# The third group of transposed probabilities moves between the two heads of the second query projection

**Trace summary.** The page is one execution under the profiler, slowest core; times in us unless marked ns, Lnnn a source line. Parts: engine busy times, 40 slices in busy tenths (PEclk is TensorE's granted clock), DMA queues, the critical chain, the costliest instruction groups (busy, mean ns, idle before and its releaser), DMA issues.

```text
span 1107.1 us, 18196 instructions
## 1 busy us (share of the span) xinstructions
PE 986.6 (89%) x5894; PEld 861.1 (78%) x5894; DVE 805.6 (73%) x1785; ACT 414.1 (37%) x1025; POOL 451.7 (41%) x633
## 2 busy tenths in 40 slices
PE   5899958999993889999998999999899999999876
PEld 4677736777773788888887888888788898888755
DVE  5767886656659867777775877777677777777676
ACT  5133354333324333333332333334233433333553
POOL 6965163111106643433433333433343343475452
PEclk9999969999996999999999999999999999999898
DMA  9410101111103001011011011011010010011002
GB/s 349 152 64 36 58 1 58 58 58 57 67 1 144 11 1 58 1 39 59 1 40 60 1 39 58 1 38 59 2 39 18 41 39 1 30 55 33 1 1 76
DMA packets 12046, 52.71 MB, mean 48 GB/s; under 512 B 1712, under 2 KB 2096, under 8 KB 8880
## 3 DMA queue, kind: packets, MB, share of 16 engines
q1 hardware_dynamic: 11952, 51.47, 13.0%
HBM read 49.37 MB, written 2.10 MB: 46 GB/s over the span
## 4 chain that ended last, share of the span: by engine, by line
PE 67%; DVE 18%; issue 8%; POOL 4%; ACT 2%; DMA 0%; DVEq 0%; ACTq 0%; SPq 0%; POOLq 0%
PE bank L1172 16%; PE bank L1174 16%; PE bank L1173 15%; PE bank L1277 5%; PE bank L1278 5%; DVE q_by_sin L1026 3%; PE bank L1440 2%; PE bank L1400 2%; PE bank L1283 2%; PE bank L1284 2%; DVE pT_lo L1030 2%; DVE q_by_cos L1021 2%; DVE stats L796 2%; DVE stats L811 1%; DVE xn_lo L832 1%
## 5 line engine op out<-in xcount | busy, mean ns | idle before, releaser
L598 POOL TENSOR_SCALAR probs<-probs,row_inv 128x128 f32<-128x128 f32 (+1 forms) x256 | 104.9, 433 | 140.0 <-DVE row_inv L1145 140.0
L557 POOL TENSOR_TENSOR qT<-q_by_cos,q_by_sin 128x512 f32<-128x512 f32 x64 | 82.5, 1290 | 194.8 <-DVE q_by_sin L1026 194.8
L736 ACT ACTIVATE probs<-probs,neg_max 128x128 f32<-128x128 f32 (+1 forms) x256 | 113.6, 445 | 97.5 <-DVE neg_max L1055 97.5
L1021 DVE TENSOR_TENSOR q_by_cos<-bank,cos_sin_T 128x512 f32<-128x512 f32 x64 | 44.2, 691 | 108.7 <-PE bank L1174 107.2
L1400 PE MATMUL bank<-ident,probs 128*128 128x128 f32 x384 | 60.8, 284 | 34.8 <-DVE pT_lo L1030 27.1
L1026 DVE TENSOR_TENSOR q_by_sin<-bank,cos_sin_T 64x512 f32<-64x512 f32 x128 | 88.2, 689 | 4.0
L722 ACT ACTIVATE pT_hi<-bank 128x512 fp32r<-128x512 f32 x96 | 57.2, 597 | 71.2 <-PE bank L1400 71.2
L1172 PE MATMUL bank<-xn_hi,qkv_odd_hi 128*128 128x256 f32 x256 | 74.7, 292 | 5.9 <-issue 5.9
L1047 DVE CUSTOM_DVE_ANT_0 probs<-bank,masks 128x128 f32<-128x128 f32 (+1 forms) x256 | 78.0, 351 | 1.5 <-PE bank L1440 0.5
L728 ACT ACTIVATE oT_hi<-bank 128x512 fp32r<-128x512 f32 x64 | 37.6, 588 | 109.7 <-PE bank L1174 109.6
L1400 PEld LDWEIGHTS bank<-ident,probs 128*128 128x128 f32 x384 | 44.4, 144 | 43.0 <-DVE pT_lo L1030 34.6
(11 more groups left out here) (182 smaller groups left out, 3308.5 us busy)
## 6 DMA issues: line engine op xcount, KB each, us to landing
f_raw<-f_w SPq DMA_DIRECT2D x14, 768.0 KB, 4.4
wo_raw<-a_wo SPq DMA_DIRECT2D x8, 1024.0 KB, 4.8
qkv_even_raw<-l_qkv SPq DMA_DIRECT2D x4, 1536.0 KB, 7.5
qkv_odd_raw<-l_qkv SPq DMA_DIRECT2D x4, 1536.0 KB, 6.7
lwo_even_raw<-l_wo SPq DMA_DIRECT2D x4, 1024.0 KB, 4.8
lwo_odd_raw<-l_wo SPq DMA_DIRECT2D x4, 1024.0 KB, 4.8
a_raw<-a_w SPq DMA_DIRECT2D x8, 320.0 KB, 3.1
x<-x_in SPq DMA_DIRECT2D x8, 256.0 KB, 4.5
```

The costliest lines, as they stand in the source:

```text
L557: nc.gpsimd.tensor_tensor(qT[:, b % 2, :, 2 * j:2 * j + 2, :].rearrange("p t h c -> p h t c"), q_by_cos[:].rearrange("p (h t c) -> p h t c ...
L598: nc.gpsimd.tensor_scalar(probs[:, c], probs[:, c], row_inv[:, j:j + 1], 1.0, ALU.mult, ALU.mult).then_inc(probs_set, 1)
L736: nc.scalar.activation(probs[:, c], probs[:, c], ACT.Exp, bias=neg_max[:, j:j + 1], scale=SCALE, accum_out=row_sum[:, j:j + 1]).then_inc(e ...
L1021: nc.vector.tensor_tensor(by_cos, q, cos_sin_T[:, 0, None, :].to_broadcast([P, G // 2, 2 * P]), ALU.mult).then_inc(q_cos, 1)
```

**Starting point.**

- median of 3 runs (lowest to highest): 1109.93 us (1104.72 to 1113.73)
- span of the profiled execution (its own time is not recorded apart from the span): 1107.1 us
- mean granted TensorE clock: 0.970 of full speed
- TensorE busy: 986.6 us (89%)
- VectorE busy: 805.6 us (73%)
- GpSimd busy: 451.7 us (41%)
- ScalarE busy: 414.1 us (37%)
- TensorE's share of the chain that ended last: 67%; VectorE 18%

**Computes.**

```python
q = _rope((x @ wq).reshape(B, S, N_Q_HEADS, HEAD_DIM), pos)
k = _rope((x @ wk).reshape(B, S, N_KV_HEADS, HEAD_DIM), pos)
v = (x @ wv).reshape(B, S, N_KV_HEADS, HEAD_DIM)
qg = q.reshape(B, S, N_KV_HEADS, G, HEAD_DIM)
scores = jnp.einsum('bqhgd,bshd->bhgqs', qg, k) * sm_scale
allowed = (j <= i) & (j > i - SLIDING_WINDOW)
attn = jax.nn.softmax(jnp.where(allowed, scores, neg), axis=-1)
out = jnp.einsum('bhgqs,bshd->bqhgd', attn, v).reshape(B, S, N_Q_HEADS * HEAD_DIM)
return out @ wo
```

**Change tried.** After the second group (`turn_p(1)`) the third group (`turn_p(2)`) is no longer issued at once. `project_q(1)` is given it as a callback, issues the 12 matmuls of its first head, then the four transposes, then the 12 matmuls of its second head. Where a slot has no projection, the third group stays where it was in the order. TensorE's wait for `q_sin` now comes ahead of the third group. The other engines' programs are as before.

```diff
-                def project_q(j):
+                def project_q(j, between=None):
...
                     for h in (0, 1):
+                        if h and between is not None:
+                            between()
                         for k in range(KT):
...
                 if third:
                     turn_p(1)
-                    turn_p(2)
                 if first:
                     pe.wait_ge(q_sin, 2 * u + 1)
-                    project_q(1)
+                    project_q(1, (lambda: turn_p(2)) if third else None)
+                elif third:
+                    turn_p(2)
```

**Estimate beforehand.** The prediction took TensorE to bound the attention stage. A net 0.9 us in each of 30 slots gives 27 us, less 2 us given back: 1109.9 - 25 = 1085 us, range 1078 to 1100 us.

**Outcome.** New time over old: 0.9715, so faster.

The changed kernel takes 1077.35 us as the median of 4 runs (1073.82 to 1080.75); the kernel before took 1107.33 us in 4 runs (1103.83 to 1113.73). The ratio is 0.9715, with a 95% interval of 0.9678 to 0.9752: about 2.8% faster, 30 us. The profiled execution took 1079.39 us and its span is 1077.6 us, at a mean granted clock of 0.965 (0.970 before).

The account below looks back on a forecast made before the run.

Parts of the forecast that it names:

- TensorE bounds this stage: Attention stage: TensorE sets the time, busy 93 to 96% over 100 us at a granted clock of 0.98 to 1.00.
- What the wait costs: Third group of transposes, waiting for the first group's pT_lo: 0.88 us goes wholly, plus about 0.1 us of drained pipeline.
- the drained pipeline: TensorE at the third group of transposes: about 0.1 us a slot saved along with the wait.
- The extra switch between projection and transposes: TensorE, second projection: one more switch adds 0.08 us a slot by the longer pitch behind a transpose.
- What is given back: VectorE before q_by_cos: its 1.22 us idle shrinks to about nothing; lateness of 0.1 us costs 3 us; 2 us taken off.
- The way to a slower kernel: VectorE: late third pT_lo starts q_by_cos 0.5 us later, 15 us more, 1125 us; slower by over 1% given 0.03.

**Why the prediction was wrong.**

The prediction was 1085 us with a range of 1078 to 1100 us; 1077.35 us lies below it by less than 1 us, which is less than the spread of the changed kernel's runs (1073.8 to 1080.8 us). The direction and the mechanism held. The sum of its terms came out too small: it forecast a gain of 25 us, and the gain was 30.0 us by the medians.

**The main cause of the gain** is the wait that stood between the second and the third group of transposes: both the first and the third group use bank 3, so the third had to wait for VectorE's pT_lo of the first, the subtraction that reads the bank last. The change fills that time with the first head of the second projection. With the old order kept and the third group put into another bank, the kernel took 1078.3 us, a ratio of 0.9738 to the kernel before; with the new order and that wait put back ahead of the projection, it took 1112.2 us, a ratio of 1.0016. So the wait makes the difference, and the place of the group does not.

**TensorE bounds this stage: held.** From 480 to 990 us, within attention, it went from 482.9 to 505.2 us busy of 510 us, and to 100% in each of the two windows of 100 us shown, at a granted clock of 0.99 to 1.00, which is its level of 2.4 GHz for nearly all of the time. The gain is none of the clock's: the mean over the span was 0.970 before and 0.965 after.

**What the wait costs: under-sized, the step that failed most.** For each slot the prediction took the 0.88 us of idle time that the trace wrote at the third group, and about 0.1 us for the drained pipeline, for which it named no row. The starts show 1.48 us between the second and the third group, where 0.36 us is the distance from a group to the next product when nothing is waited for. The loss is 1.12 us, so in place of the 0.1 us stand 0.24 us, the recorded 0.60 us of a group less 0.36 us. In addition the product behind the delayed group had come 0.41 us after it instead of 0.36 us. The term was thus 0.29 instead of 0.1 us, which is 5.7 us in 30 slots. The Trainium skill, on the page "TensorE: Matmul & The Clock Gate", section "Part 2: What happens when you issue a matmul", says that the drain of one matmul overlaps the fill of the next when they follow each other, and that an isolated one cannot hide it. The trace agrees in kind: 0.24 us of the recorded duration overlap the next instruction in the stream and are lost at the wait; that all of it is this drain was not shown. The Trainium skill's page "Perfetto Trace Analysis", section "Tensor Engine Instruction (MATMUL, LD_WEIGHTS)", says that a matmul's end in the profile is estimated; here such an end made an idle time of 0.88 us out of a loss of 1.12 us.

**The extra switch between projection and transposes: right as the prediction counts it.** It charged 0.08 us a slot for the longer pitch behind a transpose, which is what the trace has (0.20 instead of 0.12 us), and which belongs to a loss that is counted against 0.36 us. Against the eight transposes in a row of the kernel with another bank the switch costs only 0.01 us: they take 0.79 us, and two groups of four with the longer pitch take 0.36 + 0.36 + 0.08 = 0.80 us, since a second group that follows at once pays for itself what a projection would pay. Both ways of counting agree: from the start of the second group to the product behind the third it was 1.89 us with the wait, so 1.09 to 1.10 us are lost.

**What is given back: over-sized.** The prediction took off 2 us for a VectorE that comes late to the rotation of the second projection (q_by_cos). It isn't late: in the slot shown its third pT_lo ends at 709.33 us and the projection at 709.40 us, and the rotation starts at 709.43 us. In all 30 slots the rotation started 0.06 to 0.10 us after that pT_lo had ended, while it starts 0.08 us ahead of that end where VectorE has the next work waiting (the kernel with the group behind the whole projection). VectorE's idle time there did shrink from 1.22 us to nothing, as forecast.

With the measured sizes the sum is 1.12 + 0.05 - 0.08 = 1.09 us a slot, in 30 slots 32.7 us, and 1109.9 - 32.7 = 1077.2 us. The 5.7 us and the 2 us are the whole difference to the forecast gain of 25 us. That this comes so near the measured time is partly luck: 1109.9 us is the median of three runs, and from 1107.33 us, the median of four that stands with the result, the same sum gives 1074.6 us. Against the median of 19 later runs of the kernel before, 1109.84 us, the gain is 32.5 us. The trace has 1.13 us a slot over 29 slots. The profiled execution lost 3.6 us ahead of the steady slots, where the granted clock from 360 to 420 us was 0.94 and 0.89 instead of 1.00 and 0.94; that the clock alone did this, or that it came by chance, was not shown. The kernel with the third group in another bank came to the same place at 399.12 us, with a clock of 0.94 and 1.00 there.

**The way to a slower kernel: a real one, but not taken here.** The prediction's rival was a third pT_lo that comes too late for VectorE's order. With the group moved one head further, behind the whole projection, it happened: VectorE waited 1.45 us for it, TensorE lost 0.88 us a slot to the late masks of the scores and 0.19 us to the late oT_lo behind them (by the starts, in the slot shown), and the kernel took 1113.3 us, a ratio of 1.0031. The order in which VectorE takes its work decides this: the projection had ended at about 682.5 us, and the rotation began at 684.25 us, right behind the late pT_lo. The Trainium skill, on the page "TensorE: Matmul & The Clock Gate", section "Architectural detail: the array is 16× 32×32, not 1× 128×128", calls VectorE's queue strict first in, first out. The trace agrees: VectorE sat idle for the late group and did not take the rotation, whose projection had ended 1.7 us before it began.

**What to carry to other kernels.**

Where an engine waits for a buffer to come free, work that is ready and stands later in its order can fill the wait; a free buffer elsewhere does as well. Size such a wait not by the idle time of the trace, but by the distance from the last start ahead of it to the first start behind it, less the same distance where nothing waits (here 1.89 less 0.79 us). Then look how late the moved work may come: here one head of the projection (1.5 us) too far turned a gain of 30 us into a loss of 3 us, because an engine with a fixed order had the moved result in front of what the bottleneck needed next.

**What the runs showed that was not expected.**

- A wait of TensorE recorded as 0.88 us cost 1.1 us, as the recorded duration of a group of transposes reaches 0.24 us beyond the point at which another matmul starts when it is ready.
- A late matmul can leave no idle time in the trace at all: with the third group behind the whole projection, the first product with the output weights started 0.19 us late, but only 0.03 us after the recorded end of the product ahead of it.
- Breaking a run of eight transposes into two groups of four cost 0.01 us (0.80 against 0.79 us), although the first product behind each group takes 0.20 instead of 0.12 us.
- VectorE, busy 80.9% over 100 us of attention, has no idle time to speak of between the two query rotations of a slot (702.21 to 709.33 us in the one shown): the change brought TensorE to within 0.1 us of what VectorE can follow there.
